# Other due steps for the tails, the attention passes, the experts and the projection parts of a hybrid kernel

## The chip, the cores and the metric

One core of one Trainium2 chip. The metric is the device time of the core in microseconds (us). Runs of the kernel before: 14594.33, 14586.70 and 14603.95 us, median 14594.33 us. The profiled execution took 14594.12 us.

## What is computed

```python
x = x + conv(_gn(x), ...)      # two Mamba blocks, forward and backward over V = 22, 16 states
t = tokens(x)                  # 32 samples of 1408 tokens, 128 channels
t = t + attn(_ln_t(t), W1, b1, w2, b2)   # additive attention under a strict lower triangle:
                               # e = exp(sum_a w2[a] * tanh(f[i,a] + g[j,a] + b1[a]) + b2)
t = t + ffn(_ln_t(t), ...)     # softmax router, 2 of 8 experts
```

The Mamba part scans h = exp(dt * A) * h + (dt * u) * B along each sequence, sums C * h over the states, adds D * u and gates by silu(z). Everything is float32.

## The kernel before, in words

A sample of 1408 tokens is one call of `body`. The calls overlap: a call (n, prev, cur) runs the scans of sample n, the late part of sample n - 1 (attention passes of the last tokens, experts) and the projections for the next unit of work. One call starts the pipeline, one runs sample 0 alone, a loop on the chip runs the samples 1 to 31, one call drains. At each call's end all engines meet at a barrier (L1323).

**The scans.** A call has 96 steps K: 6 units u (3 chunks of sequences by 2 directions) of 16 groups g. Step K is: `exp` (K, 0) and (K, 1) on ScalarE (L824), `dbu` K on GpSimd (L774), `scan` (K, 0) and (K, 1) on VectorE (L1151), `con` K on VectorE (L1161), and for each two steps an `add` on TensorE (L962, L968). `exp` K waits for `con` K - 2, since there are two pairs of PSUM banks. After 8 steps a `gate` (L1173) takes the sum.

**The unit's preparation.** While unit u - 1 runs from step at = 16 (u - 1), unit u is prepared for: `x1` (L980, L981), `x2` (L841), `x3` (L1182) twice, for h = 0 and 1; `cp1` (L995), `cp2` (L850), `dt1` (L1003), `dt2` (L859, L860), `e` (L865), `l` (L871, a logarithm with a table load ahead and one behind it), on GpSimd `sp` (L781) and `du` (L788, L792). Then SyncE stores the results (`store`, L664), and loads them spread over the partitions (`load`, L694, one pair for each two steps, into two buffers RR); `bs` (L671), `bl` and `cl` (L680) do so for B and C. `z1` (L987), `z2` (L841), `z3` (L1195) make the gate's other factor.

**The rest.** Three blocks b of 3, 4 and 4 tiles of 128 tokens. A tail i (the order of blocks is 2 of the sample before, then 0 and 1) is `o` (L1041), `oc` (L898), `st1`, `ow` (L733), `rs1` (L805), `xb` (L657), `xt` (L1049, L1050), `yn` (L1224), `st2`, `rs2`, `xh` (L742), `xht` (L1057), `xhtc` (L904), `fr` and `gr` (L1064), `fc` (L1238 to L1243), `grc` (L909). It ends with what the attention passes of its block need. There are 21 passes of 16 `th` (a tanh on ScalarE, L882) with 4 `score` (TensorE, L1011, L1016), an `aexp` (L890), and a `mask` (L799); `sum` (L1030) and `scale` (L1206 to L1208) close a tile. 13 passes are of the sample before ("old": 2 of block 1, 11 of block 2), 3 are of block 0 and 5 of block 1. An experts' part m (blocks 1 and 2 of the sample before, then block 0) is `ms`, `rs3`, `x3n` (L751), `x3t` (L1071), `x3c` (L916), `lg` (L1078), `lgv` (L1255 to L1259), `lexp` (L921), `ge`, `rank`, `gates` (L1276 to L1281), `pt`, `ptc`, then for each tile `ex` (L1092), `exv` (L1290), `out` (L1104 to L1107), `outc` (L933), and at the end `so`, the store (L702), whose buffer the next `x3n` waits for (L749).

**What sets the order.** `plan` (L449 to L615) writes a table: job, engine, a cost in us, a due step, what it follows, and for TensorE the job that frees its PSUM bank (3 banks are shared). `arrange` (L321 to L395) goes through the table in a time of its own while the kernel is built. An engine that comes free takes the ready job with the lowest due step:

```python
put(ready[e], (jobs[f][2], next(tick), f))   # L385, L393: the due step is the key
entry = take_least(ready[e])                 # L356
if jobs[entry[2]][4] is None or free_banks:  # L357: a bank must be free
```

The order of each engine that comes out is fixed: on the chip an engine takes its jobs in that order, and waits by semaphores that count (L889 `sc_mm`, L823 `hc_done`). A job that is late holds all that stand behind it on its engine. The due step of a `th` comes from the spans of L554 by its place among the passes' columns (L556 to L564), that of `score`, `aexp`, `mask`, `sum` and `scale` from its pass's last `th`.

## Time and profile before

| | |
|---|---|
| median of 3 runs | 14594.33 us (14586.70 to 14603.95) |
| profiled execution | 14594.12 us, span 14592.3 us |
| busy in the span: VectorE | 12280.7 us (84%) |
| TensorE matmul, weight load | 12037.0 us (82%), 4924.2 us (34%) |
| ScalarE | 11453.1 us (78%) |
| GpSimd | 8912.5 us (61%) |
| DMA | 133 GB/s, 1947.30 MB |
| mean granted TensorE clock | 0.915 |

The shares are means over the whole span. PE is TensorE, PEld its weight load, DVE VectorE, ACT ScalarE, POOL GpSimd, SP SyncE. A table load counts as idle time in ScalarE's busy sum. The profile's page shows the same mix in all 40 slices but the first and the last, since the loop repeats.

### The profile page before, as it was taken

Reading aid. Unit: us, or ns where it says so; the run is one execution under the profiler, and the core shown is the slowest. Engines: PE = TensorE matmul, PEld = TensorE weight load, DVE = VectorE, ACT = ScalarE, POOL = GpSimd, SP = SyncE. Lnnn points to the kernel's source line nnn. Section 1 sums busy time; section 2 is a strip of 40 time slices with the busy share of each in tenths; the row PEclk is TensorE's granted clock in tenths of the full one; section 3 lists DMA queues with packets and bytes.
Section 4 is the critical chain, followed back from the end, with each engine's and each line's share of the span. In section 5 each row is a group of like instructions: output and inputs, shape, how many; then the busy total and the mean of one; then the engine's idle time right before and its main releaser. Section 6 shows DMA issues by size and latency. Waiting matters only on the chain. (4 is left out here: it accounts for less than half of the span.)

```text
span 14592.3 us, 193647 instructions
## 1 busy us (share of the span) xinstructions
PE 12037.0 (82%) x60268; PEld 4924.2 (34%) x60268; DVE 12280.7 (84%) x16437; ACT 11453.1 (78%) x21393; POOL 8912.5 (61%) x5847
## 2 busy tenths in 40 slices
PE   5888888888888888888888888888888888888887
PEld 1333333333333333333333333333333333333333
DVE  7888888888888888888888888888888888888884
ACT  4877878777888778887787877788877878778786
POOL 5666666666666666666666666666666666666663
PEclk8998999999999999999999999999999998999998
DMA  4444444444444444444444444444444444444442
GB/s 135 140 133 133 135 133 138 135 132 136 134 139 135 131 133 135 138 137 134 134 136 133 138 134 134 136 134 139 136 133 133 137 136 138 134 133 136 132 142 62
DMA packets 1102764, 1947.30 MB, mean 133 GB/s; under 512 B 79155, under 2 KB 1080812, under 8 KB 1101678
## 3 DMA queue, kind: packets, MB, share of 16 engines
q1 hardware_dynamic: 1101678, 1933.98, 45.4%
q8 instruction: 540, 8.85, 0.3%
q14 instruction: 546, 4.47, 0.1%
HBM read 1713.50 MB, written 220.21 MB: 133 GB/s over the span
## 5 line engine op out<-in xcount | busy, mean ns | idle before, releaser
L774 POOL TENSOR_TENSOR DBU<-RR,BR 128x924 f32<-128x924 f32 (+1 forms) x3072 | 6698.7, 2184 | 3902.2 <-DVE ps L1151 3117.5
L1151 DVE TENSOR_TENSOR_SCAN ps<-ps,DBU 128x484 f32<-128x484 f32 (+1 forms) x6144 | 6749.1, 1129 | 1322.5 <-ACT ps L824 1078.0
L882 ACT ACTIVATE THS<-GR,FC 128x512 f32<-128x512 f32 (+6 forms) x10752 | 5800.5, 597 | 244.3 <-PE ps L1016 130.6
L824 ACT ACTIVATE ps<-RR,aneg 128x484 f32<-128x484 f32 (+1 forms) x6144 | 3850.4, 643 | 1600.5 <-DVE HC L1161 1059.8
L1016 PE MATMUL ps<-THS,w2b 128*32 128x512 f32 (+8 forms) x21504 | 2682.9, 532 | 1099.0 <-ACT THS L882 1024.3
L1161 DVE TENSOR_TENSOR HC<-ps,CR 128x924 f32<-128x924 f32 (+1 forms) x3072 | 3478.6, 1133 | 86.7 <-PE ps L968 8.4
L968 PE MATMUL ps<-HC,sel 128*32 128x484 f32 (+1 forms) x12288 | 2904.6, 604 | 184.3 <-DVE HC L1161 184.1
L980 PE MATMUL ps<-XP,w_conv 128*128 128x462 f32 (+1 forms) x3088 | 1454.2, 616 | 79.2 <-DVE G L1195 38.7
L1016 PEld LDWEIGHTS ps<-THS,w2b 128*32 128x32 f32 x21504 | 541.1, 111 | 2502.2 <-ACT THS L882 1810.5
L968 PEld LDWEIGHTS ps<-HC,sel 128*32 128x32 f32 x12288 | 687.3, 115 | 1969.1 <-issue 1415.1
L1092 PE MATMUL ps<-ew,X3T 128*128 128x512 f32 x1408 | 819.9, 669 | 118.7 <-DVE PR L1290 37.4
L980 PEld LDWEIGHTS ps<-XP,w_conv 128*128 128x128 f32 x3088 | 603.6, 204 | 883.6 <-issue 722.1
L781 POOL TENSOR_TENSOR DT<-DT,SP 128x462 f32<-128x462 f32 (+1 forms) x386 | 449.2, 1181 | 450.4 <-ACT SP L871 450.4
L1030 PE MATMUL ps<-XH,EX 128*128 128x129 f32 x4224 | 614.6, 301 | 99.5 <-POOL EX L799 54.6
L1106 PE MATMUL ps<-ident,PR 128*128 128x128 f32 x5632 | 686.4, 275 | 0.0
L841 ACT ACTIVATE TH<-ps 128x462 f32<-128x462 f32 (+1 forms) x772 | 423.6, 549 | 319.1 <-PE ps L981 215.8
L1106 PEld LDWEIGHTS ps<-ident,PR 128*128 128x128 f32 x5632 | 657.2, 192 | 0.0
L1030 PEld LDWEIGHTS ps<-XH,EX 128*128 128x128 f32 x4224 | 554.0, 209 | 247.6 <-issue 137.4
L1041 PE MATMUL ps<-w_fo,G 128*128 128x128 f32 x2816 | 415.8, 317 | 243.2 <-issue 204.3
L890 ACT ACTIVATE EX<-ps,b2c 128x512 f32<-128x512 f32 (+3 forms) x672 | 393.4, 585 | 273.2 <-PE ps L1016 268.8
L987 PE MATMUL ps<-XP,w_z 128*128 128x462 f32 (+1 forms) x772 | 465.5, 692 | 141.6 <-ACT DT L860 84.8
L1290 DVE TENSOR_TENSOR PR<-ps,LP 128x512 f32<-128x512 f32 x704 | 475.3, 679 | 48.4 <-PE ps L1092 39.6
(132 smaller groups left out, 10695.7 us busy)
## 6 DMA issues: line engine op xcount, KB each, us to landing
RR<-hand SPq DMA_DIRECT2D x4096, 231.0 KB
RR<-hand SPq DMA_DIRECT2D x2056, 242.0 KB
BR<-hand_bc SPq DMA_DIRECT2D x256, 231.0 KB
CR<-hand_bc SPq DMA_DIRECT2D x256, 231.0 KB
hand<-DT SPq DMA_DIRECT2D x128, 462.0 KB, 4.6
hand<-SP SPq DMA_DIRECT2D x128, 462.0 KB, 7.0
BR<-hand_bc SPq DMA_DIRECT2D x130, 242.0 KB
CR<-hand_bc SPq DMA_DIRECT2D x130, 242.0 KB
```

Source lines behind the costliest of these rows:

```text
L774: pool.tensor_tensor(DBU[:, K % 2, :, 0:w], RR[:, K // 2 % 2, 1, g % 2, 0:w].unsqueeze(1).broadcast_to([P, NSH, w]), BR[:, u % 2, :, 0:w], ...
L824: act.activation(ps[:, DA_BANK + K % 2 * NSH + j, 0:w], RR[:, K // 2 % 2, 0, g % 2, 0:w], ACT.Exp, scale=aneg[:, d, HALF * hb + 2 * t + pa ...
L882: act.activation(THS[:, t % RING, 0:width(p, q)], GR[:, start_of(p, q):edges(p)[1]], ACT.Tanh, bias=FC[:, 16 * kt + 4 * q + r:16 * kt + 4 ...
L968: last = pe.matmul(ps[32 * t:32 * t + 32, Y_BANK, 0:w], sel[:, par, :], HC[:, (2 * b + i) % NHC, j, 0:w], start=False, stop=(2 * r + i) % ...
L980: pe.matmul(o, w_conv[:, d, t, h * P:(h + 1) * P], taken(d, c, t), start=(t == 0), stop=False)
L1016: pe.matmul(ps[32 * q:32 * q + 32, S, at:at + L], w2b[:, r, :], THS[:, (t + q) % RING, 0:L], start=(r == 0), stop=(r == 3), skip_group_che ...
L1030: last = pe.matmul(ps[:, A, 0:P + 1], EX[:, at:at + P], XH[:, kt, :], start=(kt == 0), stop=(kt == it))
L1092: pe.matmul(ps[:, A, 0:4 * P], X3T[:, k * P:(k + 1) * P], ew[:, 4 * e:4 * e + 4, :].rearrange("p e n -> p (e n)"), start=True, stop=True). ...
L1106: pe.matmul(o, PR[:, e, :], ident[:, :], start=False, stop=False)
L1151: dve.tensor_tensor_scan(a, a, DBU[:, K % 2, j, 0:w], 0.0, ALU.mult, ALU.add).then_inc(scan_done, 1)
L1161: dve.tensor_tensor(HC[:, K % NHC, :, 0:w], ps[:, DA_BANK + K % 2 * NSH:DA_BANK + K % 2 * NSH + NSH, 0:w], CR[:, u % 2, :, 0:w], ALU.mult) ...
L1290: dve.tensor_tensor(PR[:, 4 * e:4 * e + 4, :], ps[:, bank_of[("ex", m, k, e)], 0:4 * P].rearrange("p (e n) -> p e n", e=4), LP[:, k, 4 * e ...
```

## The change

The table's due steps are changed, and two edges are added: the first `exp` of a step follows the second of the step before, and so does `scan`. Costs, buffers, banks, instructions and the waits written for each job stay as they are. The due steps that move: `exp` (K - 1.0 to K - 0.98), `add`, `gate`, `x1`, `x2` and `x3` of the second half, `dt1`, `dt2`, `cp1`, `cp2`, `bl`, `load`; the tails (block 2 at 0 to -1 with its late part 3 earlier, block 0's late part 12 to 11, block 1 at 65 to 63); the four spans of the passes; the experts (block 1 at 10 to 16, block 2 at 54 to 50, block 0 at 70 to 78).

```diff
@@ -457,24 +457,24 @@
                         u, g = divmod(K, NG)
                         fresh = K >= 4 and g % 2 == 0
                         for j in range(NSH):
-                            add(("exp", K, j), "act", 0.58, K - 1.0 + 0.3 * j, K >= 2 and ("con", K - 2) or None,
-                                fresh and ("load", K // 2, 0) or None, j == 1 and ("exp", K, 0) or None)
+                            add(("exp", K, j), "act", 0.58, K - 0.98 + 0.3 * j, K >= 2 and ("con", K - 2) or None,
+                                fresh and ("load", K // 2, 0) or None, ("exp", K, 0) if j else K and ("exp", K - 1, 1) or None)
                         add(("dbu", K), "pool", 2.15, K - 0.5, K >= 2 and ("scan", K - 2, 1) or None, K and ("dbu", K - 1) or None,
                             fresh and ("load", K // 2, 1) or None, u and g == 0 and ("bl", u) or None)
                         for j in range(NSH):
                             add(("scan", K, j), "dve", 1.07, K + 0.3 * j, ("exp", K, j), ("dbu", K),
-                                j == 1 and ("scan", K, 0) or None)
+                                ("scan", K, 0) if j else K and ("scan", K - 1, 1) or None)
                         add(("con", K), "dve", 1.07, K + 0.8, ("scan", K, 1), u and g == 0 and ("cl", u) or None, K and ("con", K - 1) or None,
                             K >= NHC and ("add", (K - NHC) // 2) or None)
                     for u in range(UNITS):
                         for r in range(NG // 2):
                             b = NG // 2 * u + r
                             half = r % (HALF // 2) == 0
-                            add(("add", b), "pe", 1.6 + 0.95 * half, 2 * b + 1.9, ("con", 2 * b + 1),
+                            add(("add", b), "pe", 1.6 + 0.95 * half, 2 * b + 1.8, ("con", 2 * b + 1),
                                 half and b and ("gate", (b - 1) // (HALF // 2)) or None, b and ("add", b - 1) or None)
                         for h in range(H2):
                             i = H2 * u + h
-                            add(("gate", i), "dve", 0.57, HALF * (i + 1) + 1, ("add", HALF // 2 * (i + 1) - 1),
+                            add(("gate", i), "dve", 0.57, HALF * (i + 1) + 1.21, ("add", HALF // 2 * (i + 1) - 1),
                                 u and ("z3", u, h) or None)
                 for u in ahead:
                     at = 0 if first else NG * (u - 1)
@@ -482,14 +482,14 @@
                     old = u - 1 in ahead
                     for h in range(H2):
                         free = not first and u >= 2 and ("add", NG // 2 * (u - 2) + HALF // 2) or None
-                        add(("x1", u, h), "pe", 4.8, at + 2 + 2 * h, late, free, h and ("x1", u, 0) or old and ("x1", u - 1, 1) or None,
+                        add(("x1", u, h), "pe", 4.8, at + 1.99 + 2.4 * h, late, free, h and ("x1", u, 0) or old and ("x1", u - 1, 1) or None,
                             u - 2 in ahead and ("du", u - 2, 1) or None, frees=("x3", u, h))
-                        add(("x2", u, h), "act", 0.55, at + 3 + 2 * h, ("x1", u, h),
+                        add(("x2", u, h), "act", 0.55, at + 3.04 + 0.99 * h, ("x1", u, h),
                             h and ("x3", u, 0) or old and ("z3", u - 1, 1) or None)
-                        add(("x3", u, h), "dve", 0.57, at + 3.5 + 2 * h, ("x2", u, h))
-                        add(("dt1", u, h), "pe", 0.95, at + 7.2 + h, ("cp2", u), h and ("dt1", u, 0) or None,
+                        add(("x3", u, h), "dve", 0.57, at + 3.65 + 3.68 * h, ("x2", u, h))
+                        add(("dt1", u, h), "pe", 0.95, at + 6.99 + h, ("cp2", u), h and ("dt1", u, 0) or None,
                             frees=("dt2", u, h))
-                        add(("dt2", u, h), "act", 1.1, at + 7.6 + h, ("dt1", u, h), h and ("dt2", u, 0) or None,
+                        add(("dt2", u, h), "act", 1.1, at + 8.34 + h, ("dt1", u, h), h and ("dt2", u, 0) or None,
                             old and ("store", u - 1, 1) or None)
                         add(("e", u, h), "act", 0.58, at + 8.8 + 0.2 * h, ("dt2", u, h), h and ("e", u, 0) or None)
                         add(("sp", u, h), "pool", 1.3, at + 9.6 + 0.2 * h, ("l", u), h and ("sp", u, 0) or None)
@@ -503,10 +503,10 @@
                             ("x3", u, 1), *gfree, frees=("z3", u, h))
                         add(("z2", u, h), "act", 0.55, at + (6.5 if u == UNITS - 1 else 12.5) + h, ("z1", u, h), h and ("z3", u, 0) or None)
                         add(("z3", u, h), "dve", 0.6, at + (7 if u == UNITS - 1 else 13) + h, ("z2", u, h))
-                    add(("cp1", u), "pe", 1.9, at + 6, ("x3", u, 1), frees=("cp2", u))
-                    add(("cp2", u), "act", 0.55, at + 6.6, ("cp1", u), old and ("dt1", u - 1, 1) or None, old and ("bs", u - 1) or None)
+                    add(("cp1", u), "pe", 1.9, at + 6.23, ("x3", u, 1), frees=("cp2", u))
+                    add(("cp2", u), "act", 0.55, at + 6.83, ("cp1", u), old and ("dt1", u - 1, 1) or None, old and ("bs", u - 1) or None)
                     add(("bs", u), "sp", 1.5, at + 7.5, ("cp2", u), not first and u >= 2 and ("con", NG * (u - 2)) or None)
-                    add(("bl", u), "sp", 3.0, at + 11.5, ("bs", u), not first and u >= 2 and ("dbu", NG * (u - 1) - 1) or None)
+                    add(("bl", u), "sp", 3.0, at + 10.64, ("bs", u), not first and u >= 2 and ("dbu", NG * (u - 1) - 1) or None)
                     add(("cl", u), "sp", 3.0, at + 13, ("bl", u), not first and u >= 2 and ("con", NG * (u - 1) - 1) or None)
                     add(("l", u), "act", 3.0, at + 9, ("e", u, 1))
                     for k in range(2):
@@ -515,7 +515,7 @@
                 if cur or first:
                     for j in range(NG // 2 * UNITS if first else 2, NG // 2 * UNITS + 2):
                         for k in range(2):
-                            add(("load", j, k), "sp", 1.7, 2 * j - 3 + 0.3 * k, j > 2 and not (first and j == NG // 2 * UNITS) and ("load", j - 1, k) or None,
+                            add(("load", j, k), "sp", 1.7, 2 * j - 1.72 + 0.3 * k, j > 2 and not (first and j == NG // 2 * UNITS) and ("load", j - 1, k) or None,
                                 j % (NG // 2) == 0 and ("store", j // (NG // 2), k) or None,
                                 not first and ((("exp", 2 * j - 3, 1), ("dbu", 2 * j - 3))[k]) or None)
                     add(("xl",), "sp", 3.0, -9)
@@ -530,8 +530,8 @@
                 old_last = ("th", 16 * OLDP - 1) if OLDP else None
                 for i, b in enumerate(tails):
                     nt = len(BLOCKS[b])
-                    at = {2: 0, 0: 40, 1: 65}[b]
-                    late = {2: 0, 0: 12, 1: 0}[b]
+                    at = {2: -1, 0: 40, 1: 63}[b]
+                    late = {2: -3, 0: 11, 1: 0}[b]
                     add(("o", i), "pe", 1.1 * nt, at + 0.5, b < 2 and ("gate", 3 + 4 * b) or None, i and ("o", i - 1) or None, frees=("oc", i))
                     add(("oc", i), "act", 0.6, at + 1, ("o", i), i and ("fc", i - 1) or None)
                     add(("st1", i), "dve", 0.5 * nt + 0.2, at + 1.5, ("oc", i))
@@ -551,7 +551,7 @@
                     add(("gr", i), "pe", 0.95, at + 8 + late, ("xhtc", i), ("fr", i), b < 2 and old_last or None, frees=("grc", i))
                     add(("grc", i), "act", 0.6, at + 8.5 + late, ("gr", i))
 
-                spans = [(0, 6, 1, True), (7, 50, 2, True), (55, 64, 0, False), (71, 95, 1, False)]
+                spans = [(4, 8, 1, True), (11, 54, 2, True), (55, 66, 0, False), (73, 103, 1, False)]
                 due = {}
                 for lo, hi, b, old in spans:
                     ps_ = [p for p in range(NP) if passes[p][0] == b and (p < OLDP) == old]
@@ -590,7 +590,7 @@
 
                 for m, b in enumerate(moes):
                     nt = len(BLOCKS[b])
-                    at = {1: 10, 2: 54, 0: 70}[b]
+                    at = {1: 16, 2: 50, 0: 78}[b]
                     add(("ms", m), "dve", 0.5 * nt + 0.2, at, ("scale", done_tile[BLOCKS[b][-1]]))
                     add(("rs3", m), "pool", 0.3 * nt, at + 0.5, ("ms", m))
                     add(("x3n", m), "pool", 0.45 * nt, at + 1, ("rs3", m), m and ("so", m - 1) or None)
```

## Rows read from the trace of the kernel before

**Rows 1.** Starts of the loop's bodies, from a register step at the load of L650.

```profile
L650 SPq FUSED_REGOPS  x31: 97/98/114, 494.4 to 13953.7; - x31
```

**Rows 2.** Busy us by stretch: length; PE, PEld, DVE, ACT, POOL (x); PEclk, DMA, GB/s.

```profile
5480.00:5670.00 190.00, 156.55 (x800) 57.82 (x798) 165.13 (x202) 177.82 (x321) 119.51 (x73) 0.92 0.50 145
5670.00:5711.00 41.00, 34.60 (x132) 15.63 (x133) 39.44 (x64) 24.54 (x45) 31.96 (x27) 0.92 0.47 152
5733.00:5785.00 52.00, 45.29 (x209) 22.97 (x207) 44.34 (x81) 21.46 (x39) 30.40 (x23) 0.90 0.39 109
5785.00:5876.00 91.00, 77.36 (x361) 25.04 (x361) 77.76 (x85) 84.73 (x150) 55.38 (x34) 0.87 0.47 142
```

**Rows 3.** What VectorE waited for in that body (total, times, longest).

```profile
DVE ps L1151 <- ACT ps L824: 35.3, 14, 8.0
DVE ps L1151 <- POOL DBU L774: 6.9, 4, 2.6
```

**Rows 4.** Instructions of L882 in two stretches: ScalarE busy us (instructions), PEclk, DMA, GB/s.

```profile
5556.50:5570.60 14.10, 6.95 (x11) 1.00 0.56 153
5846.90:5857.60 10.70, 4.93 (x7) 1.00 0.40 109
```

**Rows 5.** Timeline of ScalarE behind `exp` 27: start, us, instruction, count.

```profile
5563.19 1.28 ACT L871 ACT_TABLE_LOAD   x1
5564.48 1.07 ACT L871 ACTIVATE SP<-SP 128x462 f32<-128x462 f32 x2
5565.73 1.28 ACT L890 ACT_TABLE_LOAD   x1
5567.03 0.69 ACT L890 ACTIVATE EX<-ps,b2c 128x512 f32<-128x512 f32 x1
...
5570.67 0.65 ACT L824 ACTIVATE ps<-RR,aneg 128x484 f32<-128x484 f32 x1
```

**Rows 6.** Timeline of VectorE at scans 28, 42, 62 and 90 [idle before <-releaser].

```profile
5571.43 2.31 DVE L1151 TENSOR_TENSOR_SCAN ps<-ps,DBU 128x484 f32<-128x484 f32 x2 [7.97 <-ACT ps L824]
...
5631.34 1.13 DVE L1151 TENSOR_TENSOR_SCAN ps<-ps,DBU 128x462 f32<-128x462 f32 x1 [3.83 <-ACT ps L824]
...
5722.31 2.14 DVE L1151 TENSOR_TENSOR_SCAN ps<-ps,DBU 128x462 f32<-128x462 f32 x2 [4.46 <-ACT ps L824]
...
5858.34 1.13 DVE L1151 TENSOR_TENSOR_SCAN ps<-ps,DBU 128x462 f32<-128x462 f32 x1 [7.92 <-ACT ps L824]
```

**Rows 7.** Timeline of GpSimd and TensorE around `x3t` of block 0.

```profile
5771.89 2.35 POOL L751 TENSOR_SCALAR X<-T,mv,rs 128x128 f32<-128x128 f32 x3 [5.30 <-DMA out<-X]
...
5774.38 0.87 PE L1071 MATMUL ps<-ident,X 128*128 128x128 f32 x3 [4.54 <-POOL X L751]
5775.19 3.29 PE L968 MATMUL ps<-HC,sel 128*32 128x462 f32 x8
...
5779.83 1.12 PE L1064 MATMUL ps<-YN,w1r 128*128 128x512 f32 x2
```

**Rows 8.** Timeline of VectorE in the same place (steps 73 and 74).

```profile
5776.38 1.13 DVE L1151 TENSOR_TENSOR_SCAN ps<-ps,DBU 128x462 f32<-128x462 f32 x1 [2.56 <-POOL DBU L774]
...
5781.00 0.69 DVE L1238 TENSOR_TENSOR OB<-ps,mask 128x512 f32<-128x512 f32 x1 [1.83 <-PE ps L1064]
...
5792.26 0.35 DVE L1276 TENSOR_REDUCE RK<-PR 128x24 f32<-128x192 f32 x1 [2.96 <-ACT LP L921]
```

**Rows 9.** The body's end on TensorE and VectorE.

```profile
5871.92 1.74 PE L968 MATMUL ps<-HC,sel 128*32 128x462 f32 x8
...
5881.43 0.16 DVE L1206 TENSOR_SCALAR rc<-ps 128x1 f32<-128x1 f32 x1 [2.70 <-PE ps L1030]
```

**Rows 10.** SyncE's queue at unit 5: a store, the next load; landing of both stores.

```profile
5795.84 0.46 SPq L664 DMA_DIRECT2D hand<-SP  x1
5803.40 7.01 SPq L694 DMA_DIRECT2D RR<-hand  x8
...
DMA to landing us min/median/max: 2.7/6.0/7.5
```

## The prediction

> **What bounds the kernel now.** I began with the page: VectorE is busy 84% of the span, TensorE 82%, ScalarE 78%, and the 40 slices are alike. So one body of the loop is enough. Its 31 starts lie (13953.7 - 494.4) / 30 = 448.6 us apart [rows 1], and a saving of 1 us in a body is 31 us in the run.
>
> Next, the busy time by stretch [rows 2]. No engine is the bound all through. From 5480 to 5670 us (steps 8 to 51) ScalarE holds 177.82 of 190 us, and the table loads come on top. From 5670 to 5711 us it holds only 24.54 of 41 us while VectorE holds 39.44: the old passes are finished and the next are not ready. It is the same from 5733 to 5785 us, with 21.46 of 52 us. From 5785 us to the end 84.73 of 91 us are busy again. ScalarE's work is badly spread rather than too much.
>
> Then the waits [rows 3]. VectorE waits for `exp` 35.3 us in 14 waits, for `dbu` only 6.9 us. Four waits make up most of the 35.3 us [rows 6]: 7.97 us before scan 28, 3.83 before scan 42, 4.46 before scan 62, 7.92 before scan 90. The reader is to see what ScalarE does meanwhile. It is not idle: between `exp` 27 and `exp` 28 it runs 11 `th` in 6.95 us [rows 4], an `aexp` of 0.69, and the unit's `dt2`, `e` and `l` with two table loads of 1.28 [rows 5]. The order was fixed at build time, and those `th` have due steps of 24.0 to 26.8, `exp` 28 has 27.
>
> **The change part by part.** No instruction, byte or buffer is added; the order moves. The two new edges cost nothing: `exp` and `scan` already come in rising steps, since each step waits for the `con` two before. They keep that so where `load` gets a later due step.
>
> First, scan 28. The old passes of block 2 move from the span 7 to 50 to 11 to 54, each `th` 4 steps later, so all 11 now stand behind `exp` 28 (27.02). That takes 6.95 + 0.69 = 7.6 us from in front of it. The unit's `l` stays there, and with its loads it is a block of 1.28 + 1.07 + 1.28 = 3.6 us [rows 5], which `exp`, only two steps ahead, can't bridge. I take 7.97 - 3.5 = 4.5 us of gain, between 0 (the `th` slip in elsewhere) and 7.97. The displaced `th` have room: ScalarE is idle 41 - 24.54 = 16 us in the stretch that follows.
>
> Here a page speaks against me. The Trainium skill, ScalarE: Activation LUTs, section What ACT_TABLE_LOAD costs, has 2.66 us for a switch of table, a drain with it. Estimated by that page, the block of `l` would be 2.8 us longer, and the gains at scans 28 and 90 smaller by so much each. The trace agrees with its 1.28 us for the load, but `l` starts at 5564.48, 0.01 us behind the load's end, so no drain shows.
>
> Second, scan 42: `exp` (42, 1) at 41.32 now comes ahead of `dt2` (3, 1) at 41.34, and the `th` around are gone. I take 1.5 of the 3.83 us, because `l` then stands before `exp` 43; bounds 0 and 3.83.
>
> Third, scan 62: a burst of 16 `th` of block 0. The span 55 to 64 becomes 55 to 66, and only the last 3 pass behind `exp` 62. I take 0.5 of 4.46 us; bounds -1 (they come due no later than before) and 4.46.
>
> Fourth, `x3t` of block 0. TensorE stands 4.54 us at it for `x3n`, which waits 5.30 us for a store [rows 7], and behind it stand an `add` (then 3.29 us at the lower clock, against 1.74 for the same eight matmuls in [rows 9]) and `fr` of the tail of block 1, at 5779.83. Experts of block 0 go from 70 to 78, that tail from 65 to 63: `fr` has due step 70.5, `x3t` 79.5. So `fr` no longer waits for `x3t`. VectorE's waits of 2.56 and 1.83 us go; the 2.96 us before `gates` I take to recur at the new place [rows 8]. Gain 4.4, between 0 and 7.35 us.
>
> Fifth, scan 90. Six `th` stand in front of `exp` (90, 1), 4.93 less the table load of 1.28, that is 3.65 us [rows 4]. Their due steps rise by 6, and `exp` (90, 1) with 89.32 passes `dt2` (6, 1) with 89.34. I take 3.0 of 7.92 us, since the rest of that unit's work remains; bounds 0 and 7.92.
>
> Sixth, the end. The span 71 to 95 becomes 73 to 103. By their due steps 30% of its 80 `th`, some 23 of them, lie behind the last `exp` (94.02). If ScalarE has no gap for them earlier, 23 x 0.6 = 13 us follow the last scan. But they start sooner, with `fc`, and fill gaps. I take 3 us lost, near to the 2.70 us that VectorE waits for the last `sum` today [rows 9]; bounds 0 and 13.
>
> Seventh, the preparation of a unit. `x3` (u, 1) goes from at + 5.5 to at + 7.33, `cp1` and `cp2` 0.23 later, `dt2` 0.74. Against that the `th` no longer stand before `cp2` and `dt2`. The store of unit 5 is issued at 5795.84 and the load that needs it at 5803.40, with 6.0 us to landing [rows 10]: little is to spare. I take 1.5 us lost over six units; bounds 0 and 15 (the second rival).
>
> Eighth, the first tail goes ahead of `x1`: 0.5 us gained, between 3 and -2. The later `load`, the earlier `bl`: what a load waits for last is its buffer (L690), whatever its due step, so I take 0, between 6.9 us either way, the waits for `dbu` today [rows 3]. `gate`, `add`: 0, covered by VectorE's scans. The experts of blocks 1 and 2, moved by +6 and -4: 0, the same work between the same scans.
>
> Sum for a body: 4.5 + 1.5 + 0.5 + 4.4 + 3.0 + 0.5 - 3.0 - 1.5 = 9.9 us. A check on the last stretch: ScalarE is nearly full there, so it can only end sooner by as much as `fc` comes sooner. `fr` could follow at 5769.9, 10 us before 5779.83; I claim 4.4 + 3.0 - 3.0 = 4.4. For the run: 31 x 9.9 = 307 us. The bodies outside the loop I leave at 0. The profiled execution took 14594.12 us, as good as the median of 14594.33, so 14594 - 307 = 14287, rounded 14290 us.
>
> **The rivals.** One: ScalarE gives nothing back. Up to 5670 us it has 12 us idle, and its table loads take most of that; if the `th` come back in front of other `exp` as they left these, the first, second and fifth terms go. Left are 0.5 + 4.4 + 0.5 - 1.5 and half of the end's cost, 2.4 us: 31 x 2.4 = 74, 14520 us. For it: 177.82 of 190. Against: the idle 16 us right behind. Chance 0.18.
>
> Two, slower: the preparation comes late. The place is SyncE's `store` of each unit, on which `load` of the next unit's first groups waits, and behind it every other load. 1.83 steps of 3.3 us are 6 us; if half of it arrives at the store in 5 of 6 units, that is 15 us in place of 1.5. 9.9 - 13.5 = -3.6 us: 31 x 3.6 = 112, 14706 us. It decides from the point where the store lands after the buffer is free; in unit 5 it is there already [rows 10]. Against: the `th` that held `cp2` and `dt2` are gone. Chance 0.15.
>
> Three, slower too: the passes' tail. With 13 us at the end in place of 3 the sum is 0, and TensorE then works with gaps: an `add` of 3.29 in place of 1.74 us after each [rows 7, 9], twice or thrice, 4 us: 14594 + 124 = 14718 us. The skill's page TensorE: Matmul & The Clock Gate, Part 1, says the same of an idle TensorE, half the clock until it has been busy again; the trace agrees, as those two rows show. Chance 0.07.
>
> Four: gains and losses meet, or the new table orders the engines nearly as the old one: 14594 us, chance 0.08.
>
> **How the numbers follow.** The forecast, gains of 4.5 to 18 us in a body, has 0.52. A measurement of this kernel can tell 0.2% (29 us, 1 us in a body) from no change. Faster by more: 0.52 + 0.18 = 0.70. Within: 0.08. Slower by more: 0.15 + 0.07 = 0.22. The range goes down to 14594 - 31 x 18 = 14036, say 14040 (nearly all of the four waits and the one at `x3t` gone), and up to 14690, which takes in the small losses and leaves out the larger of the slower cases.
>
> **What would show it.** Right: the waits before scans 28 and 90 under 5 us; `fr` of block 1's tail before `x3t` of block 0, without a wait at `x3t` between them; `th` filling ScalarE from before 5785 us in the body; the period under 440 us. Wrong: new waits for `exp` as long elsewhere (rival one); SyncE's stores later in the unit, with `dbu` or `exp` waiting for RR (two); a run of `th` behind the last `con` of a body and a longer end (three); the same period with the same waits (four).

## The result, and the profile after

Runs of the kernel after the change: median 14441.18 us (14439.59 to 14461.19, 4 runs), beside 14596.11 us for the kernel before on the same chip. The ratio is 0.9897, with a 95% interval of 0.988 to 0.9914: 1.03% faster. Forecast were 14290 us, 2.1%. The direction and the range held, half of the gain did not come. The step of the prediction that failed is its list of losses: it has 4.5 us in a body, and 28.1 us came, first of all at the preparation of a unit (its seventh term, 1.5 us taken, 7.2 measured).

The page after, its busy times, and the starts of the bodies:

```profile
span 14437.4 us, 193647 instructions
## 1 busy us (share of the span) xinstructions
PE 12080.6 (84%) x60268; PEld 4948.3 (34%) x60268; DVE 12331.1 (85%) x16437; ACT 11467.7 (79%) x21393; POOL 8908.3 (62%) x5847
```

```profile
L650 SPq FUSED_REGOPS  x31: 97/98/114, 498.8 to 13805.1; - x31
```

The count of instructions is the same on every engine, as it should be. A body takes (13805.1 - 498.8) / 30 = 443.5 us against 448.6 [rows 1]: 5.1 us less, and 31 x 5.1 = 158 us is the whole gain. VectorE's busy time rose by 50 us with the same instructions; the last section says why.

I compare a body that starts at 5365.62 us, where the one read for the prediction starts at 5436.46. The windows at the same places in it, with the columns of [rows 2]:

```profile
5408.90:5598.90 190.00, 161.74 (x755) 57.22 (x755) 170.06 (x210) 170.97 (x294) 120.95 (x73) 0.93 0.52 146
5598.90:5639.90 41.00, 35.30 (x209) 18.07 (x203) 37.00 (x56) 30.51 (x68) 32.19 (x29) 0.88 0.48 144
5661.90:5713.90 52.00, 49.15 (x253) 23.42 (x253) 49.26 (x82) 33.32 (x68) 34.23 (x26) 0.97 0.43 119
5713.90:5804.90 91.00, 70.99 (x360) 26.20 (x350) 74.18 (x85) 76.74 (x136) 50.32 (x32) 0.89 0.49 143
```

Up to the third row it is what the change was to do. ScalarE is evened out: 177.82 to 170.97, 24.54 to 30.51, 21.46 to 33.32 us. VectorE does 4.9 us more work in each of the first and third stretch, 2.4 less in the second. The fourth row gives part of it back: 74.18 in place of 77.76 us.

The waits of that body (total, times, longest) say on whom:

```profile
POOL DBU L774 <- DMA RR<-hand: 34.4, 9, 11.0
...
ACT ps L824 <- DMA RR<-hand: 18.5, 6, 4.5
DVE ps L1151 <- ACT ps L824: 16.4, 11, 5.3
...
DVE ps L1151 <- POOL DBU L774: 14.0, 5, 6.9
ACT THS L882 <- PE ps L1016: 12.4, 9, 6.4
```

VectorE's waits for `exp` fell from 35.3 to 16.4 us, those for `dbu` doubled from 6.9 to 14.0 [rows 3]. Behind `dbu` stands the transfer into RR.

**Scan 28.** ScalarE, and VectorE in the same place, as [rows 5, 6] before:

```profile
5486.90 1.28 ACT L871 ACT_TABLE_LOAD   x1
5488.20 1.07 ACT L871 ACTIVATE SP<-SP 128x462 f32<-128x462 f32 x2
5489.28 1.28 ACT L824 ACT_TABLE_LOAD   x1
5490.58 1.25 ACT L824 ACTIVATE ps<-RR,aneg 128x484 f32<-128x484 f32 x2
```

```profile
5490.25 1.79 DVE L1298 BATCH_NORM_STATS2 st<-XL 128x6 f32<-128x352 f32 x4
5492.08 0.27 DVE L1300 BATCH_NORM_AGGREGATE mv<-st 128x2 f32<-128x24 f32 x1
5492.26 1.11 DVE L1151 TENSOR_TENSOR_SCAN ps<-ps,DBU 128x484 f32<-128x484 f32 x1
...
5496.59 2.22 DVE L1151 TENSOR_TENSOR_SCAN ps<-ps,DBU 128x484 f32<-128x484 f32 x2
```

In the order that is written now, `l` stands a step earlier, before `exp` 27 (at 5490.58), and no `th` and no `aexp` stands between the two. The block of 3.7 us is still there, but VectorE has other work beside it. Scan 27 (5492.26) starts without a wait, and so does scan 28 (5496.59), in place of 7.97 us.

**`x3t` of block 0.** TensorE:

```profile
5692.58 1.13 PE L1064 MATMUL ps<-YN,w1r 128*128 128x512 f32 x2
...
5728.51 0.55 PE L1071 MATMUL ps<-ident,X 128*128 128x128 f32 x3 [3.80 <-ACT EX L890]
```

`fr` (L1064) starts 327.0 us into the body; before it was 343.4 [rows 7]. `x3t` comes 36 us behind it.

**The start of unit 5's scans.** SyncE, GpSimd and VectorE:

```profile
5712.11 0.46 SPq L664 DMA_DIRECT2D hand<-SP  x1
5720.05 25.89 SPq L694 DMA_DIRECT2D RR<-hand  x16
```

```profile
5730.90 4.23 POOL L774 TENSOR_TENSOR DBU<-RR,BR 128x924 f32<-128x924 f32 x2 [8.06 <-DMA RR<-hand]
```

```profile
5733.07 2.14 DVE L1151 TENSOR_TENSOR_SCAN ps<-ps,DBU 128x462 f32<-128x462 f32 x2 [6.88 <-POOL DBU L774]
```

The store is issued 346.5 us into the body, 12.9 earlier than in [rows 10], and yet it is late: the scans reach step 80 sooner still. The load starts 7.9 us behind the store, `dbu` 80 another 10.9 us on.

**The end.** ScalarE and VectorE:

```profile
5793.34 1.20 ACT L824 ACTIVATE ps<-RR,aneg 128x462 f32<-128x462 f32 x2
5794.48 3.05 ACT L882 ACTIVATE THS<-GR,FC 128x448 f32<-128x448 f32 x6
5798.72 0.69 ACT L890 ACTIVATE EX<-ps,b2c 128x512 f32<-128x512 f32 x1 [1.19 <-PE ps L1016]
5799.31 5.69 ACT L882 ACTIVATE THS<-GR,FC 128x384 f32<-128x384 f32 x12
5806.05 0.58 ACT L890 ACTIVATE EX<-ps,b2c 128x384 f32<-128x384 f32 x1 [1.05 <-PE ps L1016]
```

```profile
5796.60 1.12 DVE L1161 TENSOR_TENSOR HC<-ps,CR 128x924 f32<-128x924 f32 x1
5801.37 0.16 DVE L1206 TENSOR_SCALAR rc<-ps 128x1 f32<-128x1 f32 x1 [3.65 <-PE ps L1030]
...
5809.25 0.16 DVE L1206 TENSOR_SCALAR rc<-ps 128x1 f32<-128x1 f32 x1 [4.95 <-PE ps L1030]
```

18 `th` run behind the last `exp`, and the last `scale` comes 12.7 us behind the last `con`. Before it was 3.8: the last `con` at 5877.60, the `scale` in [rows 9]. (12.7 is from the start of the one to the start of the other, and so is 3.8.)

**The account.** I put every wait of VectorE over 0.4 us to its job, mean of nine bodies of either trace. Gone: scan 28 8.0, scan 90 7.6, scan 62 4.0, scan 42 3.8, the three at `fc` and `gates` of the last tail and experts and scan 73 7.5, scan 12 1.7, a `gate` and a `z3` 2.0: 34.6 us. Come: the first scans of the units 7.2 (3.0 to 10.2), `yn` of the two later tails 5.3, the last two `scale` 5.7, scans 11, 51, 59 and 91 6.4, `fc`, `z3` and others 3.5: 28.1 us. That is 6.5 us less waiting. VectorE's busy time went up by 50.4 / 31 = 1.6 us in a body, and 6.5 - 1.6 = 4.9 is, within the spread of the bodies, the 5.1 us by which a body became shorter.

### The profile page after: what moved, and what is told of

The parts are those of the page before. It is cut to its first block and busy times, and to the rows that moved or that the text cites. A ratio compares the mean times of both kernels' runs of the same rounds, so it can differ in the third digit from the quotient of the medians.

```text
span 14437.4 us, 193647 instructions
## 1 busy us (share of the span) xinstructions
PE 12080.6 (84%) x60268; PEld 4948.3 (34%) x60268; DVE 12331.1 (85%) x16437; ACT 11467.7 (79%) x21393; POOL 8908.3 (62%) x5847
## 5 line engine op out<-in xcount | busy, mean ns | idle before, releaser
L882 ACT ACTIVATE THS<-GR,FC 128x512 f32<-128x512 f32 (+6 forms) x10752 | 5718.8, 598 | 443.3 <-PE ps L1016 379.0
L824 ACT ACTIVATE ps<-RR,aneg 128x484 f32<-128x484 f32 (+1 forms) x6144 | 3786.2, 642 | 1473.3 <-DVE HC L1161 711.7
L1016 PE MATMUL ps<-THS,w2b 128*32 128x512 f32 (+8 forms) x21504 | 2779.9, 529 | 974.6 <-ACT THS L882 798.4
L968 PE MATMUL ps<-HC,sel 128*32 128x484 f32 (+1 forms) x12288 | 3168.2, 640 | 228.7 <-DVE HC L1161 228.5
L968 PEld LDWEIGHTS ps<-HC,sel 128*32 128x32 f32 x12288 | 736.4, 120 | 2322.9 <-issue 1696.1
L980 PE MATMUL ps<-XP,w_conv 128*128 128x462 f32 (+1 forms) x3088 | 1359.5, 583 | 50.0 <-PEq L1323 31.2
L1016 PEld LDWEIGHTS ps<-THS,w2b 128*32 128x32 f32 x21504 | 591.4, 112 | 2181.0 <-ACT THS L882 1329.9
L980 PEld LDWEIGHTS ps<-XP,w_conv 128*128 128x128 f32 x3088 | 566.7, 193 | 786.5 <-issue 699.1
L799 POOL TENSOR_TENSOR EX<-EX,above 128x128 f32<-128x128 f32 x352 | 160.7, 457 | 791.8 <-ACT EX L890 790.0
L962 PE MATMUL ps<-XC,diag 128*128 128x462 f32 (+1 forms) x768 | 476.6, 707 | 57.9 <-DVE G L1173 57.6
```

The source lines that it names most:

```text
L824: act.activation(ps[:, DA_BANK + K % 2 * NSH + j, 0:w], RR[:, K // 2 % 2, 0, g % 2, 0:w], ACT.Exp, scale=aneg[:, d, HALF * hb + 2 * t + pa ...
L882: act.activation(THS[:, t % RING, 0:width(p, q)], GR[:, start_of(p, q):edges(p)[1]], ACT.Tanh, bias=FC[:, 16 * kt + 4 * q + r:16 * kt + 4 ...
L962: pe.matmul(ps[:, Y_BANK, 0:w], diag[:, d, h, :], XC[:, u % 2, h, 0:w], start=True, stop=False, skip_group_check=True)
L968: last = pe.matmul(ps[32 * t:32 * t + 32, Y_BANK, 0:w], sel[:, par, :], HC[:, (2 * b + i) % NHC, j, 0:w], start=False, stop=(2 * r + i) % ...
L980: pe.matmul(o, w_conv[:, d, t, h * P:(h + 1) * P], taken(d, c, t), start=(t == 0), stop=False)
L1016: pe.matmul(ps[32 * q:32 * q + 32, S, at:at + L], w2b[:, r, :], THS[:, (t + q) % RING, 0:L], start=(r == 0), stop=(r == 3), skip_group_che ...
```

## The experiments

"Before" and "the change" are the two kernels; a ratio is always to the kernel before on the same chip. One per cent is 146 us, 4.7 us in a body. All numbers "in a body" that stand in no row are means of seven bodies of the trace, where nothing else is said; such means differ by 1 to 3 us with the seven that are taken.

| kernel | us | ratio (95%) |
|---|---|---|
| the change | 14441.18 | 0.9897 (0.988 to 0.9914) |
| e1: before + spans | 14725.53 | 1.0126 (1.011 to 1.0143) |
| e2: before + tails + experts | 14286.0 | 0.9829 (0.9813 to 0.9845) |
| e3: before + projections | 14516.51 | 0.9981 (0.9972 to 0.9991) |
| e4: before + steps and edges | 14455.09 | 0.9936 (0.9917 to 0.9955) |
| e7: before + experts of block 0 | 14303.92 | 0.9795 (0.9778 to 0.9811) |
| e8: before + tails | 14618.8 | 1.0007 (0.9997 to 1.0017) |
| e5: change - spans | 14917.67 | 1.0208 (1.0191 to 1.0225) |
| e6: change - last span | 14498.46 | 0.9923 (0.9907 to 0.994) |
| e13: change - experts of block 2 | 14443.68 | 0.9915 (0.9898 to 0.9931) |
| e17: change - projections | 14530.19 | 0.9995 (0.9986 to 1.0005) |
| e18: change - `x3`'s step | 14181.85 | 0.9751 (0.9729 to 0.9772) |
| e9: e7 + steps and edges | 14229.26 | 0.9762 (0.9745 to 0.9778) |
| e10: e7 + first two spans | 14664.2 | 1.0068 (1.0052 to 1.0085) |
| e11: e7 + last span | 14445.05 | 0.992 (0.9901 to 0.9939) |
| e16: e9 + projections | 14631.7 | 1.0046 (1.0029 to 1.0063) |
| e14: e2 + steps and edges | 14463.7 | 0.9925 (0.9903 to 0.9948) |
| e15: e2 + projections | 14733.59 | 1.0113 (1.0096 to 1.013) |
| e12: change, short `dbu` | 14036.96 | 0.9635 (0.9616 to 0.9654) |

"Steps and edges" are `exp`, `add`, `gate`, `load` and the two edges; "projections" are `x1` to `dt2`, `cp1`, `cp2`, `bl`.

### The parts alone

e1, the four spans:

```diff
-                spans = [(0, 6, 1, True), (7, 50, 2, True), (55, 64, 0, False), (71, 95, 1, False)]
+                spans = [(4, 8, 1, True), (11, 54, 2, True), (55, 66, 0, False), (73, 103, 1, False)]
```

> Only the four spans of the passes as in the change. Theory (the due steps of the th take most of the waits before exp, the last span to 103 gives part of it back at the end): the waits before scans 28, 62 and 90 fall from 20 us to under 8 us in a body, the block at x3t of block 0 stays at 4 to 5 us, the end grows by 5 us; 14594 - 31 x 4 = 14470 us. Rival (the tails and experts carry the gain): within 30 us of 14594 us. Rival (parts do not add, each alone disorders the table): over 14625 us.

It is slower. The wait of 8.0 us before scan 28 only moved: scan 27 waits 6.1 us. That before scan 62 is gone, but `scale` 9 and 10 wait 11.1 us, and the last old `th` moved from 231.6 to 253.9 us. With it goes a chain: `scale` 5 (239.6 to 263.0) must come before the experts of block 2, these hold TensorE, and `o` of the last tail comes at 323.1 in place of 300.3. That chain was nowhere in my sum.

e2, tails and experts:

```diff
-                    at = {2: 0, 0: 40, 1: 65}[b]
-                    late = {2: 0, 0: 12, 1: 0}[b]
+                    at = {2: -1, 0: 40, 1: 63}[b]
+                    late = {2: -3, 0: 11, 1: 0}[b]
-                    at = {1: 10, 2: 54, 0: 70}[b]
+                    at = {1: 16, 2: 50, 0: 78}[b]
```

> Only the due steps of the tails and of the three experts' parts as in the change. Theory: the wait at x3t of block 0 (4.5 us) leaves the way of fr, fc of block 1's tail comes some 10 us sooner in the body, but the waits before scans 28, 42 and 90 stay at 8, 4 and 8 us; 14594 - 31 x 3 = 14500 us. Rival (tails and experts carry the gain): 14450 us or less. Rival (parts do not add): over 14625 us.

It takes off 1.71%, more than the whole change.

e3, the projections (`x1`, `x2`, `x3`, `dt1`, `dt2`, `cp1`, `cp2`, `bl` as in the change; one of them shown):

```diff
-                        add(("x3", u, h), "dve", 0.57, at + 3.5 + 2 * h, ("x2", u, h))
+                        add(("x3", u, h), "dve", 0.57, at + 3.65 + 3.68 * h, ("x2", u, h))
```

> Only x1, x2, x3, cp1, cp2, dt1, dt2 and bl as in the change. Theory: dt2 of the second half behind exp takes some of the waits before scans 42 and 90, and the later x3 puts the stores 2 to 3 us later; 14594 us within 30 us. Rival (the later preparation costs, the second rival of the prediction): stores later by 3 us or more in the units, dbu waits for loads over 25 us in a body, 14594 + 31 x 3 = 14690 us.

0.19% off: the interval leaves out 1, but it is below the 0.2% that I had said can be told. The waits before scans 42, 62 and 90 are gone, and new ones stand before scans 43 (4.9 us), 91 (4.8) and 10 (4.2, from 1.0), in the manner of rival one.

e4, the steps and edges (two of them shown):

```diff
-                                ("load", j, k), "sp", 1.7, 2 * j - 3 + 0.3 * k
+                                ("load", j, k), "sp", 1.7, 2 * j - 1.72 + 0.3 * k
-                                j == 1 and ("scan", K, 0) or None)
+                                ("scan", K, 0) if j else K and ("scan", K - 1, 1) or None)
```

> Only exp, add, gate and load with the two edges as in the change. Theory: a few neighbours with near due steps change places, loads go out as before; 14594 us within 30 us. Rival (the later due step of the loads costs): dbu waits for loads over 25 us in a body in place of 15, 14594 + 31 x 2 = 14656 us.

0.64% off, which neither my theory nor its rival had. The waits at steps 42 and 90 move from the second half of the step to the first and stay nearly as long (3.7 and 6.4 us); that before scan 62 is gone.

e7, one number, and e8, the tails of e2 alone:

```diff
-                    at = {1: 10, 2: 54, 0: 70}[b]
+                    at = {1: 10, 2: 54, 0: 78}[b]
```

> The kernel before with only the experts of block 0 moved from 70 to 78. Theory (TensorE's block at x3t holds fr): fr of block 1's tail goes ahead of x3t, fc comes 8 us sooner in the body, 14543 - 31 x 4 = 14420 us. Rival (the tail's own due step, 65 to 63 and block 2's -3, does the work): within 30 us of 14543 us.

> The kernel before with only the due steps of the tails. Theory: fc of the first tail 6 us sooner as in the run with tails and experts, fr of the last one no longer behind x3t (71.5) since its due step is 70.5; 14543 - 31 x 4 = 14420 us. Rival (x3t's own move is needed): 14510 us or more.

e8 can't be told from before: the wait at `fc` is gone, and unit 5's first scan waits 3.9 us in place of 1.1. e7 is the finding: moving the experts of block 0 from 70 to 78 takes off 2.05%, 9.6 us in a body, twice what the whole change does. TensorE and VectorE there:

```profile
5647.33 1.04 PE L1003 MATMUL ps<-CP,w_dt 41*128 41x462 f32 x2
5648.30 1.98 PE L1064 MATMUL ps<-YN,w1r 128*128 128x512 f32 x4
```

```profile
5649.53 0.62 DVE L1173 TENSOR_TENSOR G<-ps,G 128x462 f32<-128x462 f32 x1
5650.07 0.68 DVE L1238 TENSOR_TENSOR OB<-ps,mask 128x512 f32<-128x512 f32 x1
5650.78 0.69 DVE L1242 TENSOR_REDUCE FC<-OB 128x64 f32<-128x512 f32 x1
```

`fr` follows `dt1` with no idle time, and `fc` waits for nothing. It comes at 335.0 in place of 343.4 us in a body, the passes that wait for it start 8.3 us sooner, and the wait of 7.6 us before scan 90 is gone, with the spans as before. Waits before scans 28, 42 and 62 stay (8.0, 3.8, 3.3 us).

But e8 shows that an early `fr` is not enough. There `fr` comes at 333.3 us, as early as in e7, and the first `th` of block 1 at 337.3 in place of 348.3, yet no time is gained (means of all 29 bodies here). The 16th of these `th` is at 360.2, where it was before (360.3; e7 352.5): `x3c` and `lexp` of the experts, whose due steps are still at 70, and the `dt2`, `e` and `l` of unit 5 stand among them on ScalarE. The waits before scan 90 keep 5.5 of their 7.6 us.

TensorE's granted clock differs too. It was 0.911 to 0.916 in the runs of the kernel before on that chip, 0.923 to 0.927 in e7's and 0.903 to 0.906 in e8's. Between 330 and 350 us of the body it stands at the lower of its two levels, 1.2 GHz, for 11.9 us before, where TensorE waited at `x3t`, for 0.9 us in e7 and for 6.9 in e8. How much of e7's gain comes by the clock and how much by the order was not separated.

### Parts taken out of the change

e5 has the old spans, e6 only the last of them (71 to 95):

```diff
-                spans = [(4, 8, 1, True), (11, 54, 2, True), (55, 66, 0, False), (73, 103, 1, False)]
+                spans = [(4, 8, 1, True), (11, 54, 2, True), (55, 66, 0, False), (71, 95, 1, False)]
```

> The whole change, but the four spans of the passes as before. Theory (the spans are what costs, the parts add as their ratios 0.9829 x 0.9981 x 0.9936 = 0.975): 14230 us, with the last scale within 5 us of the last con. Rival (the spans cost only beside the old tails and experts, whose th came late anyway): within 30 us of the change's 14441 us.

> The whole change, but only the last span (block 1's passes) back from 73 to 103 to 71 to 95. Theory (the tail behind the last con, 12 us of th, aexp, mask and sum, is the whole cost of the spans): the last scale within 5 us of the last con, 14441 - 31 x 7 = 14220 us. Rival (the spans of the old passes and of block 0 cost as well, since they hold sum, experts and fc of block 0): 14350 us or more, and fc of block 0's tail still at 269 us in the body.

Both theories fell; of the rivals, that of e6 came out as written (above 14350 us, `fc` of block 0's tail at 270 us). In e6 the tail behind the last scan is back to 3.4 us, but the last `con` comes at 433.6 in place of 428.4 us. That the denser `th` slow the scans before it is a reading, not tested. And the `scale` at the end comes 4 us sooner than in the change while the body is 2.4 us longer: the body does not end with the passes there. The next one starts 5.3 us behind the last instruction of TensorE, VectorE and ScalarE (1.6 us in the change), and 2.7 us behind the last packet of the loads into RR, for which SyncE waits ahead of the barrier. In e5 GpSimd waits for loads longest of all kernels. Its wait, and that of the change:

```profile
POOL DBU L774 <- DMA RR<-hand: 1581.6, 373, 11.2
```

```profile
POOL DBU L774 <- DMA RR<-hand: 891.2, 207, 11.0
```

The kernel before has 499.8 us. The difference from the change is 22 us of GpSimd's time in a body; e5's body is 16 us longer by the starts of the bodies.

### Added to the move of block 0

e9 is e7 with the edit of e4; e10 is e7 with the first two spans (those of the old passes), e11 with the fourth:

```diff
-                spans = [(0, 6, 1, True), (7, 50, 2, True), (55, 64, 0, False), (71, 95, 1, False)]
+                spans = [(4, 8, 1, True), (11, 54, 2, True), (55, 64, 0, False), (71, 95, 1, False)]
```

```diff
-                spans = [(0, 6, 1, True), (7, 50, 2, True), (55, 64, 0, False), (71, 95, 1, False)]
+                spans = [(0, 6, 1, True), (7, 50, 2, True), (55, 64, 0, False), (73, 103, 1, False)]
```

> Experts of block 0 at 78 and, of the change, exp, add, gate and load with the two edges. Theory (parts that touch other places add): 0.9795 x 0.9936 of the kernel before, 14200 us for 14590. Rival (each new order meets its own waits, so parts do not add): 14300 us or more.

> Experts of block 0 at 78 and, of the change, the first two spans (old passes at 4 to 8 and 11 to 54). Theory (the th behind exp take the waits before scans 28 and 62, and run under VectorE's full stretch later): 6 us less in a body than with the experts alone, 14110 us for 14590 before. Rival (the displaced th hold back scores, sums, the experts of block 2 and fc of block 0, and the waits come back there): 14300 us or more.

> Experts of block 0 at 78 and, of the change, the last span 73 to 103. Theory (the sixth term: th behind the last con): the last scale comes 11 to 13 us behind the last con in place of 3, the body is 5 us longer than with the experts alone, 14450 us for 14590 before. Rival (the th start early enough to be done): 14300 us within 30.

e9: the gains of e7 (2.05%) and e4 (0.64%) nearly add, to 2.38%. e11 costs 1.25% over e7, 5.9 us in a body. VectorE at its end:

```profile
5791.96 1.12 DVE L1161 TENSOR_TENSOR HC<-ps,CR 128x924 f32<-128x924 f32 x1
5798.15 0.64 DVE L1173 TENSOR_TENSOR G<-ps,G 128x462 f32<-128x462 f32 x1 [5.07 <-PE ps L968]
...
5805.77 0.16 DVE L1206 TENSOR_SCALAR rc<-ps 128x1 f32<-128x1 f32 x1 [5.80 <-PE ps L1030]
```

13.8 us from the last `con` to the last `scale`: my sixth term by itself, twice its size. By the starts of the bodies it costs 4.6 us, though the last `scale` comes 10.5 us later, since e7's bodies do not end with the passes either:

```profile
5738.02 5.28 SPq L694 DMA_DIRECT2D RR<-hand  x7
...
5750.99 0.64 DVE L1173 TENSOR_TENSOR G<-ps,G 128x462 f32<-128x462 f32 x1 [2.49 <-PE ps L968]
...
5755.74 0.36 SPq L650 DMA_DIRECT2D XL<-in_x  x1
```

In e7 a body starts 2.4 to 2.5 us behind the last packet of the loads in each of 25 bodies, and 5.1 us behind the last instruction of the three engines on average. A longer tail of the passes is free until it reaches that point.

e10 costs 2.73% over e7, 12.8 us in a body. The chain of e1 is there: `scale` 5 at 263.3, `o` at 324.5 us. But it is not the whole. VectorE is busy longer with the same instructions, by 233.0 us or 7.5 us in a body; e7's page, then e10's:

```profile
PE 11887.7 (83%) x60268; PEld 4884.8 (34%) x60268; DVE 12241.1 (86%) x16437; ACT 11448.5 (80%) x21393; POOL 8920.4 (62%) x5847
```

```profile
PE 12173.6 (83%) x60268; PEld 4992.1 (34%) x60268; DVE 12474.1 (85%) x16437; ACT 11446.9 (78%) x21393; POOL 8941.7 (61%) x5847
```

The last section says what stretches them. In the change `o` comes at 298.9, with the same two spans.

e13 asks whether the experts at 50 do that:

```diff
-                    at = {1: 16, 2: 50, 0: 78}[b]
+                    at = {1: 16, 2: 54, 0: 78}[b]
```

> The change with the experts of block 2 put back from 50 to 54, nothing else. Theory (the new spans hold the pass before scale 5 back by some 12 us, and the earlier due steps of the experts and of the tail of block 1 are what brings the output step o 2 back to 299 us of the body): o 2 comes late again, at 315 us or later, the preparation step fc 2 after it, and the time is 14600 to 14750 us. Rival (the experts' own due step is of no weight, the tail at 63 does it alone): o 2 stays at about 300 us and the time within 0.3% of the change's 14441 us.

They don't: 305.1 us, and a time that can't be told from the change's. The tail of block 1 at 63, ahead of those experts, does not do it alone either: e17, below, has it too, and `o` at 317.6. What brings `o` back stays open.

### What made e5 slow

> The kernel before with the new tails, all three new due steps of the experts, and the steps of exp, add, gate and load with their two edges; old projections, old spans. It was measured that tails and experts alone take 0.983 of before, and that with the steps and the projections besides (the change without its spans) it is 1.021. Theory A (the earlier tails and experts and the later loads cannot stand together: the loads then land behind the tails' transfers and GpSimd waits for them): this kernel is slow, 1.01 or more, with over 1300 us of dbu waiting for a load. Theory B (the projections are what does not fit): this kernel stays at 0.985 or below, and GpSimd's wait for loads is under 900 us.

> The kernel before with the new tails, all three new due steps of the experts and the new projection steps; the loads, exp, add and gate as before, no new edges, old spans. Theory A (late loads are needed for the loss): at or below 0.99 of before, GpSimd's wait for loads about the 500 us of before. Theory B (the projections do not fit with the tails): 1.01 or more, with the waits of the whole change without its spans.

> The kernel before with the experts of block 0 at 78, the steps of exp, add, gate and load with their edges, and the new projection steps; tails, the other experts and spans as before. Block 0 with the steps alone measured 0.9762, the projections alone 0.9981. If the parts add, as block 0 and the steps did: 0.974 or 14200 us. If the earlier bl and the x1, x3 and dt2 moves meet the later loads, as they may in the change without its spans, it is above 0.985.

e14, e15 and e16 put together the edits of e2 and e4, of e2 and e3, and of e9 and e3. The projections do it, theory B: beside the tails and experts they cost 2.84% (e15 over e2), beside block 0 and the steps the same 2.84% (e16 over e9), beside all but the spans 2.83% (e5 over e14). Alone they took 0.2% off. The steps and edges, the later loads among them, cost 0.96% over e2 too, so theory B held in part only. In e15 the first scans of the units wait 13.0 us in a body (before 3.0, e2 6.8, e14 4.7, e5 13.3, the change 10.2) and GpSimd waits for loads as in e5:

```profile
POOL DBU L774 <- DMA RR<-hand: 1487.2, 339, 11.2
```

Not all of the loss is waiting: VectorE's busy time rises by 237.8 us from e2 to e15 (12161.0 to 12398.8) and by 185.6 from e14 to e5 (12288.1 to 12473.7), 7.7 and 6.0 us in a body out of some 15; from e9 to e16 it is 61.1, 2.0 us of 12. In e16 they wait only 3.3 us, and the loss lies elsewhere: `x3` (4, 1) runs at 253.3 in place of 248.5 us, `x1` (5, 0) behind the scores at 296.4 in place of 266.2, and `o` at 310.7 in place of 300.8 (one body for the first two).

e17 takes all the projection steps out of the change, e18 only `x3`'s:

```diff
-                        add(("x3", u, h), "dve", 0.57, at + 3.65 + 3.68 * h, ("x2", u, h))
+                        add(("x3", u, h), "dve", 0.57, at + 3.5 + 2 * h, ("x2", u, h))
```

> The whole change with all projection steps (x1, x2, x3, dt1, dt2, cp1, cp2, bl) as before. Measured so far: the projections add 2.8% to block 0 with the steps (0.9762 to 1.0046) and 2.9% to tails with experts (0.9829 to 1.0113), though alone they take 0.2% off. Theory (they cost the same in the whole change): 0.960 to 0.966 of before, 14000 to 14080 us, and the new spans stop being of use. Rival (the new spans already hide what the projections do, as they brought the change from 1.0208 to 0.9897): within 1% of the change, 0.983 to 0.993.

> The whole change with only x3's step as before (the second half of a unit comes due at 5.5 steps instead of 7.33, so that cp1, dt1 and z1, which wait for it, are not held). Theory (x3 is what costs: with it VectorE's x3 4,1 ran at 253.3 instead of 248.5 us of the body and cp1 4 at 254.4 instead of 250.2): the same time as the whole change with all old projection steps, within 0.5%. Rival (x1 or dt2, which put x1 5,0 behind the attention scores at 296 us instead of 266): within 0.5% of the change, and the kernel with all old projection steps differs from it.

Again both of my theories fell. e17 is 1.0% slower than the change, though its units start with 1.3 us of wait in place of 10.2: the last old `th` slips from 244.0 to 248.7, `o` from 298.9 to 317.6. e18 is 1.5% faster than the change, and not to be told from e9, the other fastest. Its units start with 6.1 us of wait, `fc` of the second tail comes at 257.5 in place of 269.1 us, and the scans end at 422.3 in place of 428.4. So `x3` at 7.33 costs, and the other projection steps together gain, in this surrounding.

How far one number reaches, by comparing the orders that the table writes for a body: `x3`'s step alone takes 172 of ScalarE's 638 jobs, 69 of TensorE's 244 and 59 of VectorE's 385 out of their sequence. The move in e7 does so for 33, 28 and 16.

## Why the forecast held in direction and not in size

**Waits at the scans (first, second, third, fifth term).** The places were right, and each size too small: 8.0, 3.8, 4.0 and 7.6 us went, where I took 4.5, 1.5, 0.5 and 3.0. The mechanisms are not borne out one by one. The new spans alone (e1) move the first wait to scan 27 (6.1 of 8.0 us) and leave that at scan 42 at 3.5; the projections alone move this one to scan 43 (e3), the steps alone to the half step before (e4). The wait at scan 62, which I gave to the span of block 0, is gone in e1, e2, e3 and e4 alike. Only together did the parts remove the waits without a new one beside them, and that was not foreseen, so it is luck. Behind the load at 5489.28 `exp` starts 0.02 us after its end, so the drain that I had weighed does not show here either. I had left the block of `l` its 3.5 us at scans 28 and 90; it costs VectorE nothing, since other work lies beside it. But the fifth was booked to the wrong part: e7 removes it with the old spans, since `fc` comes sooner and the `th` spread out.

**`x3t` of block 0 (fourth).** Right, and half its size. I counted the waits at VectorE, 2.56 and 1.83 us, and bounded the term at 7.35. In e7 `fr` comes 8.1 us sooner, ScalarE's last 80 `th` wait for it, and a body is 9.6 us shorter. My bound on the last stretch had the 10 us, and I set it aside. That `fr` is the cause by itself is not shown: e8 has it as early and gains nothing. The experts must leave its followers' way too, and the clock is a second cause that no run here separates.

**The end (sixth).** The mechanism was right, the size was not: 3 us taken, near to what the kernel of before showed. e11 measures 5.9 by the ratios and 4.6 by the starts of the bodies. The prediction has no word on what else ends a body, the last loads into RR. The 23 `th` by due step were 18 in the trace; ScalarE did stand idle for 14.3 of the last 91 us, but in waits for `score` and for RR, where the order gave it no `th` that was ready.

**The unit's preparation (seventh).** This is the term that failed most. 1.5 us taken, 7.2 measured at the units' first scans. I compared the store with its place of before. The store did not come later, the scans came sooner, and the slack of [rows 10] was gone. Rival two had the place and, with `x3`'s later step, a part of the cause: e18 shows that this step holds 4.1 of the 10.2 us (10.2 to 6.1). Its price rests on steps of 3.3 us; a step is 448.6 / 96 = 4.7 us long, so 1.83 steps are 8.6 us, and its 15 us would have been 21. These waits are not a price by themselves either: e17 has 8.9 us less of them and is 1.0% slower.

**Costed at nothing.** "The same work between the same scans" was said of the experts of blocks 1 and 2, and of the tails no more than 0.5 us. In the change `yn` of the later tails waits 5.3 us more, and scans 11, 51, 59 and 91 wait 6.4. "No instruction is added" left out that the same instructions can take longer: 1.6 us in a body here. The two edges "cost nothing" as a reason, but they break ties: with them alone a few neighbours change places in the order written (5 of VectorE's 385 jobs).

**The sum.** 14.4 us of gains against 4.5 of losses were forecast, and 34.6 against 28.1 stand in the account. Two terms of the losses were mis-sized (4.5 us taken, 12.9 measured), and 15.2 us had no term at all. The deeper fault is that the terms were added, and the parts don't add: the projections are worth -0.2% alone, +2.8% in three surroundings with the old spans, and -1.0% with the new ones (e17 to the change). The spans are worth +1.3% alone, +0.7% beside all but the projections (e14 to e17), and -3.1% with these (e5 to the change).

**The rivals.** One did not come in the change, where the waits for ScalarE halved; in e1 and e3 it did, as waits beside the old places. Three is there in its mechanism (a tail of 12.7 us), without its loss over the whole. Four did not come. A correction to two sentences ahead: a table load is counted in ScalarE's busy time. In [rows 4] six `th` and one load make the seven instructions and 4.93 us. So 177.82 of 190 us left 12 us idle, more than I allowed rival one.

**Open.** Why spans and projections, each a loss beside the rest, are a gain together was not settled; nor were the shares of the order, the clock and the stretched instructions in any part; the runs only show that both are needed. In numbers 0.7 + 2.8 = 3.5% were to be expected over e14, and the change is 0.3% below it. No kernel with the tail at 63 alone was run.

## What to carry to other kernels

Where a table of due steps writes the order, price a moved job by how much sooner or later the work that depends on it starts, not by the wait seen at one engine, and follow that work to its end (in e8 its first job came 11.0 us sooner and its sixteenth no sooner). Recompute the slack of each transfer against the new pace, since a store that is no later can become late when its user comes sooner. Run the parts of such a change alone and in pairs before keeping it: here one number out of some twenty gave twice what all of them gave. Parts that gain alone can cost together, so their gains must not be summed. And compare the busy time of the same instructions, since an order changes that as well.

## What the runs showed of the hardware

**Some of VectorE's instructions wait for GpSimd's.** `XP` (L1320) is one instruction in a body. Its duration (ns min, median, max) before, after, in e5 and in e12:

```profile
L1320 DVE TENSOR_SCALAR XP<-XL,gm,gsm x33: 991/991/1015, 47.4 to 14285.6; 128x1408 f32<-128x1408 f32 x33
```

```profile
L1320 DVE TENSOR_SCALAR XP<-XL,gm,gsm x33: 1014/1993/1999, 46.6 to 14140.5; 128x1408 f32<-128x1408 f32 x33
```

```profile
L1320 DVE TENSOR_SCALAR XP<-XL,gm,gsm x33: 1015/2990/2999, 46.9 to 14641.0; 128x1408 f32<-128x1408 f32 x33
```

```profile
L1321 DVE TENSOR_SCALAR XP<-XL,gm,gsm x33: 1005/1005/1016, 46.2 to 13744.1; 128x1408 f32<-128x1408 f32 x33
```

The same instruction on the same data takes 1, 2 or 3 us by its place in the order. A pair of rows after the change shows how, VectorE's L1259 and GpSimd's `dbu` in whose time it starts:

```profile
5737.72 1.42 DVE L1259 TENSOR_TENSOR LP<-LG,MX 128x24 f32<-128x24 f32 x1
```

```profile
5736.95 2.15 POOL L774 TENSOR_TENSOR DBU<-RR,BR 128x924 f32<-128x924 f32 x1 [1.82 <-DMA RR<-hand]
```

`dbu` ends at 5739.10, L1259 at 5739.14; its shortest take 0.18 us. Over the run I summed what such small instructions (L1140, L1243, L1259, L1270, L1277, L1281, L1320 and a few like them) take beyond their line's shortest, where it is over 0.4 us. That is 192 us before and 240 after, and every one of them overlaps an instruction of GpSimd. The scans and `con`, with an operand in PSUM, keep their durations. e12 is the test:

```diff
-                            pool.tensor_tensor(DBU[:, K % 2, :, 0:w],
+                            pool.tensor_tensor(DBU[:, K % 2, :, 0:V],
```

> The change with dbu of GpSimd on 22 columns of each state in place of 462 or 484 (DBU set to zero once, so most of B * u is left out of the scan). Theory (a VectorE instruction that starts while a GpSimd instruction runs waits for its end): the VectorE instructions that take over 0.4 us more than their shortest fall from 240 us in all to under 40 us, VectorE's busy time from 12331 us to under 12150 us. Rival (those instructions are long by themselves): 12331 us within 40, the 240 us stay.

The sum falls from 240 to 1 us and VectorE's busy time from 12331.1 to 12066.0. The kernel leaves out most of `dbu` (22 columns of 462 or 484), so its 14036.96 us hold more than the lock: no wait for `dbu` either. The Trainium skill, SBUF — State Buffer, Who interferes with whom, calls the port pair that the two engines share an exclusive lock. By it an instruction of VectorE with two inputs in SBUF contends with one of GpSimd that reads SBUF, and one with at most one such input, outside the two-port modes, does not. The trace agrees: L1259 has two such inputs, and it ended 0.04 us behind `dbu`; the scans and `con` have one.

The order decides how often that happens, and this is no small term. VectorE's busy time with the same 16437 instructions is 12161.0 us in e2 and 12474.1 in e10, 313.1 us or 10 us in a body apart, as much as e7 gains.
